# Router's logits from loaded router columns in four column tiles of the array; the routed down stage with both weight parts in one moving run

## The chip, the cores and the metric

The kernel runs on one core of a Trainium2 chip. The metric is the device time of one execution in microseconds. Engines by their names in the profile: PE is TensorE (PEld its weight loads), DVE is VectorE, ACT is ScalarE, POOL is GpSimd, SP is SyncE.

## What is computed

2048 token numbers pick rows of a codebook, which go through a two-layer network; two minimal GRU layers and a mixture of experts are added, each behind a layer norm. Cut to the last part, where the change lies:

```python
def geglu(x, w1, w2, w3):
    return jax.nn.gelu(x @ w1, approximate=False) * (x @ w2) @ w3
shared = geglu(xf, w1s, w2s, w3s)          # xf: 2048 x 256, inner width 1024
logits = xf @ Wg                           # Wg: 256 x 8
idx = jnp.argmax(logits, axis=-1)
for e in range(N_EXPERTS):                 # 8
    y = geglu(xf, W1[e], W2[e], W3[e])
    final = final + jnp.where((idx == e)[:, None], y, 0.0)
return (shared + final)
```

## The kernel before

Everything is float32. To use the faster float32r products each operand is split into a high and a low part, and `mm3` (L247 to L251) makes one product out of three: high by high, high by low, low by high. The 2048 rows are 16 tiles of 128 rows, in four blocks (b = 0 to 3) of four tiles. The order of each engine is written by hand.

The first part of the program is one loop over chunks c = 0 to 55 on every engine. Chunks 0 to 31 are the token network, chunks 32 to 55 the shared expert, eight chunks to a block; a chunk has an up product (12 moving runs of 512 columns) and, two chunks later, a down product (12 runs of 256, `chunk_down`). Tables by chunk number (`X2T`, `LOG`, `ST`, `UNIT` and their `_END` forms) say after which chunk the other steps of a block are slotted in, so that PE has a long product to run while DVE and ACT prepare the next step. Names without `_END` stand before the chunk's `chunk_down`, those with it behind.

For the router, `x2_transposes(b)` puts the normalised block, transposed, into banks 6 and 7 of PSUM; ACT copies it to `xlT`; `router_logits(b)` (L582 to L590) multiplies with the 8 columns of `wgs`. Here the stationary operand is a 128 x 128 piece of `xlT`, the moving operand the 8 columns: 4 tiles x 2 halves of the 256 inner columns = 8 products, results side by side in 32 columns of bank 6 (`FLIP`). DVE's `take_logits` copies them to `logits` and raises `logits_taken`, for which the next user of the bank waits: `x1_transposes(3)` for block 0, `state_transposes(3)` (L555 to L568) for block 1, `x2_transposes(3)` for block 2, and `choose_experts` (DVE) for block 3. Then `rank_products` (PE) and `place_experts` (DVE) count the rows of each expert and give each row a place.

In the second part rows are sorted by expert into 20 tiles in this run (16 full ones and the remainders). Per tile i PE runs `g_transposes(i - 1)`, `up_half` twice (24 runs of 512), `row_transposes(i + 1)` and `down(i - 1)`: for each of 8 inner pieces one `mm3` with a piece of `gTp` stationary and 256 columns of `w_slots` moving, the high parts of the weights at `slot + o`, the low parts `PART` elements behind. DVE gates the halves (L1282), splits the next expert's weights where a tile brings a new expert (L1301, three times), copies the result to `y_row` (`take_routed`, L1324) and splits `gTp`; POOL stores `y_row` to its tokens. The third part finishes the shared expert.

Of the kernel before, what the change touches and what calls it, by code (L numbers as in the profile page):

```python
# [5 lines left out]
P = 128  # L6
ALU = mybir.AluOpType
# [12 lines left out]
def build(nc, idx, codebook, tok_w1, tok_b1, tok_w2, tok_b2, gru_wz, gru_bz, gru_wh, gru_bh,  # L20
# [45 lines left out]
    LOG = {43: 3}  # L66
    LOG_END = {31: 0, 38: 1, 41: 2}
# [13 lines left out]
    with ExitStack() as ctx:  # L81
# [28 lines left out]
        r_rows = region(17)  # L110
# [60 lines left out]
        wgs = small("wgs", [P, KD, EXPERTS])  # L171
# [63 lines left out]
        logit_ps = sem("logit_ps"); logits_taken = sem("logits_taken"); onehot_steps = sem("onehot_steps"); onehot_done = sem("onehot_done")  # L235
# [44 lines left out]
        def _(sp):  # L280
# [5 lines left out]
            sp.dma_start(wgs[:], wg).then_inc(small_land, 16)  # L286
# [148 lines left out]
        def _(pe):  # L435
# [145 lines left out]
            def router_logits(b):  # L581

                pe.wait_ge(xl_act, 2 * b + 2)
                if b == 0:
                    pe.wait_ge(small_land, 64)
                pe.wait_ge(xb_lo, 2 * b + 2)
                for i in range(BT):
                    for k in range(KD):
                        last = pe.matmul(ps[:, FLIP, i * EXPERTS:(i + 1) * EXPERTS], xlT[:, k, i * P:(i + 1) * P],  # L589
                                         wgs[:, k, :], start=(k == 0), stop=(k == KD - 1))  # L590
                last.then_inc(logit_ps, 1)

# [31 lines left out]
            for c in range(AHEAD):  # L624
                if c < MLP:
                    early_down = c % HC == 0 and c > 0
                    if early_down:
                        chunk_down(c - LAG, 0)
                    mlp_up(c)
                else:  # L630
                    early_down = False
                    shared_up(c, 0)
                if c in ST:
                    state_transposes(ST[c])
                if c in X1T:
# [7 lines left out]
                if c == RANK:  # L643
                    rank_products()
                if c == ROW:
                    pe.wait_ge(router, 1)
                    row_transposes(0)
                if c in UNIT:
                    unit(UNIT[c][0])
                if c >= LAG and not early_down:  # L650
                    chunk_down(c - LAG, 0)
                if len(UNIT.get(c, ())) > 1:
                    unit(UNIT[c][1])
                if c in X1T_END:
                    x1_transposes(X1T_END[c])
                if c in ST_END:
                    state_transposes(ST_END[c])
                if c in X2T_END:
                    x2_transposes(X2T_END[c])
                if c in LOG_END:  # L660
                    router_logits(LOG_END[c])

# [11 lines left out]
            def down(i, slot):  # L674
# [21 lines left out]
            def routed_tile(i, first_downs=False):  # L696
# [13 lines left out]
                down(i - 1, ((last + 1) & 1) * SLOT)  # L710
# [24 lines left out]
            down(back - 1, EXPERTS % 2 * SLOT)  # L735
# [214 lines left out]
        def _(dve):  # L950
            dve.memset(zero_row[:, 0:D], 0.0).then_inc(zero_set, 1)
            dve.memset(ones[:], 1.0)
            dve.memset(half[:], 0.5)
# [228 lines left out]
            for c in range(AHEAD):  # L1182
# [14 lines left out]
                if c - 1 in LOG_END:  # L1197
                    take_logits(LOG_END[c - 1])
# [6 lines left out]
                if c >= MLP:  # L1205

                    shared_gated(c)
                    if c == 32:
                        row_stats(2, 1)
                        row_moments(2, 1)  # L1210
# [10 lines left out]
                    if c == 41:  # L1221
                        normalise(2, 3)
                chunk_lo(c)
# [15 lines left out]
                if c in LOG:  # L1239
                    take_logits(LOG[c])  # L1240
# [12 lines left out]
                if c == 22:  # L1253
                    row_stats(2, 0)
                    row_moments(2, 0)
                if c == 38:
                    row_stats(2, 2)
                    row_moments(2, 2)
# [8 lines left out]
                if c == 43:  # L1267
                    choose_experts()
# [51 lines left out]
            def take_routed(i, stored=None, count=1):  # L1320
# [3 lines left out]
                dve.tensor_copy(y_row[:], ps[:, 7, 0:D]).then_inc(y_taken, count)  # L1324
# [80 lines left out]
```

## Time and profile before

| | us |
|---|---|
| median of 3 runs | 500.68 (500.57 to 501.41) |
| profiled execution | 501.2 |
| its span, first to last instruction | 499.2 |
| PE busy | 491.3 (98%) |
| PEld busy | 432.7 (87%) |
| DVE busy | 319.8 (64%) |
| ACT busy | 248.6 (50%) |
| POOL busy | 70.1 (14%) |

The span is what the page divides by; the 2.0 us around it belong to the execution but to no instruction. A product on PE is recorded from its start to a modelled end, and the next starts well before that, so the price of a product is read from the distance between starts, and a gap in the stream from a start that comes late. A float32 product that is not float32r is recorded as two instructions.

### The profile page before, as it was taken

The page shows a single profiled execution, that of the slowest core. Times are in us where ns is not written, and L with a number is a line of the kernel's source. Part 1 is how long each engine was busy: PE and PEld are TensorE (multiplying, and loading weights), DVE is VectorE, ACT ScalarE, POOL GpSimd, SP SyncE. Part 2 cuts the span into 40 slices and gives each one's busy share as a digit, 9 for nine tenths or more (in the row PEclk, how much of TensorE's full clock was granted, in tenths as well). Part 3 has the DMA queues.
Part 4 walks back from the last instruction along what each step waited for, and adds up shares of the span by engine and source line. Part 5 has one row for each costly group of instructions (what it writes and reads, how often), then busy time and mean ns, then how long its engine had stood idle before and what let it go on. Part 6 is the DMA issues. An engine that isn't in the chain of part 4 may idle for free.

```text
span 499.2 us, 9287 instructions
## 1 busy us (share of the span) xinstructions
PE 491.3 (98%) x2928; PEld 432.7 (87%) x2929; DVE 319.8 (64%) x531; ACT 248.6 (50%) x378; POOL 70.1 (14%) x85
## 2 busy tenths in 40 slices
PE   8999999999999999999999999999999999999997
PEld 6898888888888888988888898898898898898886
DVE  2576778678676868757634866834857476557364
ACT  3665774574663463433434765523654457254321
POOL 4421031011011001103360001001001000101110
PEclk9999999999999999999999999999999999999999
DMA  4999010000000003000454356530546074500352
GB/s 131 369 264 230 3 42 1 0 1 1 2 1 1 1 0 142 29 0 33 137 170 106 139 224 219 194 110 32 190 162 236 21 259 135 194 32 32 108 189 84
DMA packets 22569, 52.70 MB, mean 106 GB/s; under 512 B 6064, under 2 KB 16304, under 8 KB 18576
## 3 DMA queue, kind: packets, MB, share of 16 engines
q1 hardware_dynamic: 16880, 42.39, 26.0%
q0 software_dynamic: 2640, 7.22, 4.0%
q10 hardware_dynamic: 3024, 2.75, 1.9%
q8 instruction: 16, 0.26, 0.2%
q14 instruction: 9, 0.07, 0.0%
HBM read 41.85 MB, written 10.51 MB: 105 GB/s over the span
## 4 chain that ended last, share of the span: by engine, by line
PE 92%; DVE 3%; issue 2%; ACT 1%; DMA 1%; POOL 0%; POOLq 0%; DVEq 0%
PE ps L249 28%; PE ps L251 28%; PE ps L250 27%; PE ps L689 3%; PE ps L589 1%; PE ps L607 1%; PE ps L531 1%; PE ps L578 1%; PE ps L566 1%; DMA q<-codebook_in,idx_sb 1%; DVE stats L1034 1%; POOL q L362 0%; DVE v_gate L1065 0%; ACT a_gate L828 0%; ACT t_gate L826 0%
## 5 line engine op out<-in xcount | busy, mean ns | idle before, releaser
L969 DVE TENSOR_TENSOR hT<-ps,hT 128x512 fp32r<-128x512 f32 x64 | 43.9, 686 | 40.0 <-ACT hT L768 22.3
L1301 DVE TENSOR_TENSOR w_slots<-stage,w_slots 128x2048 f32 x24 | 54.8, 2287 | 15.2 <-ACT w_slots L908 15.0
L249 PE MATMUL ps<-w_slots,xTp 128*128 (+1 forms) x160 | 64.2, 401 | 0.2
L251 PE MATMUL ps<-w_slots,xTp 128*128 (+1 forms) x160 | 62.5, 391 | 0.0
L250 PE MATMUL ps<-w_slots,xTp 128*128 (+1 forms) x160 | 62.2, 389 | 0.0
L420 POOL DMA_INDIRECT y_tokens<-y_row,row_ids x23 | 22.4, 975 | 199.2 <-DVE y_row L1324 188.4
L249 PE MATMUL ps<-w_slots,gTp 128*128 (+1 forms) x160 | 46.8, 293 | 0.0
L779 ACT ACTIVATE hT<-ps 128x512 fp32r<-128x512 f32 x32 | 19.1, 598 | 53.0 <-DVE ps L975 48.9
L251 PE MATMUL ps<-w_slots,gTp 128*128 (+1 forms) x160 | 45.3, 283 | 0.0
L250 PE MATMUL ps<-w_slots,gTp 128*128 (+1 forms) x160 | 45.2, 283 | 0.0
L1282 DVE TENSOR_TENSOR g_buf<-ps,gelu_buf 128x512 f32<-128x512 f32 x40 | 26.8, 685 | 28.2 <-PE ps L251 28.2
L908 ACT ACTIVATE w_slots<-stage 128x2048 f32 x21 | 40.3, 1917 | 3.9 <-issue 3.9
L975 DVE TENSOR_TENSOR ps<-ps,gelub 128x512 f32<-128x512 f32 x32 | 22.3, 697 | 30.8 <-PE ps L251 25.7
L766 ACT ACTIVATE ps<-ps,b 128x512 f32<-128x512 f32 x32 | 21.1, 661 | 41.0 <-PE ps L251 41.0
L932 ACT ACTIVATE gTp<-ps 128x512 fp32r<-128x512 f32 x40 | 21.7, 596 | 39.0 <-PE ps L689 39.0
L924 ACT ACTIVATE gelu_buf<-ps 128x512 f32<-128x512 f32 x40 | 23.9, 598 | 29.8 <-PE ps L251 26.0
L775 ACT ACTIVATE gelub<-ps 128x512 f32<-128x512 f32 x32 | 19.2, 599 | 38.6 <-PE ps L251 35.0
L249 PE MATMUL ps<-w2p,hT 128*128 128x256 f32 x128 | 36.9, 288 | 1.4 <-DVE res L1004 1.2
L249 PE MATMUL ps<-w_slots,hT 128*128 128x256 f32 x128 | 36.5, 285 | 0.0
L251 PE MATMUL ps<-w_slots,hT 128*128 128x256 f32 x128 | 36.2, 283 | 0.0
L251 PE MATMUL ps<-w2p,hT 128*128 128x256 f32 x128 | 36.2, 283 | 0.0
L250 PE MATMUL ps<-w_slots,hT 128*128 128x256 f32 x128 | 36.2, 283 | 0.0
(181 smaller groups left out, 1279.5 us busy)
## 6 DMA issues: line engine op xcount, KB each, us to landing
stage<-ew_in SPq DMA_DIRECT2D x24, 1024.0 KB, 4.9
x_sorted<-zero_row SPq DMA_DIRECT2D x25, 128.5 KB
x_row<-x_sorted ACTq DMA_DIRECT2D x21, 128.0 KB
stage<-w1s_in SPq DMA_DIRECT2D x2, 1024.0 KB, 8.1
fetched<-y_tokens SPq DMA_DIRECT2D x4, 512.0 KB, 5.2
out_rows<-fetched SPq DMA_DIRECT2D x3, 512.0 KB, 2.8
first_stage<-tok_w_in SPq DMA_DIRECT2D x1, 1024.0 KB
first_stage<-tok_w_in SPq DMA_DIRECT2D x2, 512.0 KB
```

What stands on the lines that cost most here:

```text
L249: pe.matmul(dst, lhs_hi, rhs_hi, start=start, stop=False, skip_group_check=shares_bank)
L250: pe.matmul(dst, lhs_hi, rhs_lo, start=False, stop=False, skip_group_check=shares_bank)
L251: return pe.matmul(dst, lhs_lo, rhs_hi, start=False, stop=stop, skip_group_check=shares_bank)
L420: pool.indirect_dma_start(out=y_tokens, out_offset=bass.IndirectOffsetOnAxis(ap=row_ids[:, i:i + 1].bitcast(I32), axis=0), in_=y_row[:], i ...
L766: act.activation(bank, bank, ACT.Gelu_apprx_tanh, bias=b1[:, c % HC:c % HC + 1]).then_inc(h_gelu, 1)
L908: act.activation(w_slots[:, bass.ds((e & 1) * SLOT + c * WCH, WCH)], stage[:, c, :], ACT.Copy).then_inc(split_hi, 1)
L924: act.activation(gelu_buf[:, n, :], ps[:, 2 * n, :], ACT.Gelu).then_inc(gelu_done, 1)
L932: act.activation(gTp[:, 0, n * BT:(n + 1) * BT, :].rearrange("p c n -> p (c n)"), ps[:, 4 + n, :], ACT.Copy).then_inc(gT_hi, 1)
L969: dve.tensor_tensor(hT[:, c % RING, 1, :], ps[:, bank, :], f32(hT[:, c % RING, 0, :]), ALU.subtract).then_inc(h_lo, 1)
L975: dve.tensor_tensor(bank, bank, gelub[:], ALU.mult).then_inc(s_gated, 1)
L1282: dve.tensor_tensor(g_buf[:, n * NB:(n + 1) * NB], ps[:, 2 * n + 1, :], gelu_buf[:, n, :], ALU.mult).then_inc(g_done, 1)
L1301: dve.tensor_tensor(w_slots[:, bass.ds(to + (PART + c * WCH), WCH)], stage[:, c, :], f32(w_slots[:, bass.ds(to + c * WCH, WCH)]), ALU.subt ...
```

## The change

Logits: the operands change places. `wgs` is widened to 32 columns per half (24 of them zero) and becomes the stationary operand, 128 x 32; the 128 columns of a tile's `xlT` are the moving operand. The four tiles of a block go to the four column quarters of the array (`tile_position`) and come out in four quarters of the partitions of bank 6, transposed (expert by row). DVE copies that 128 x 128 square to SBUF (`copy_logits`), PE transposes it back (`turn_logits`), and `take_logits` picks the 32 columns. In blocks 0 and 2 the logits move ahead of the `chunk_down` of their chunk and the turn stands behind it; in block 1 the turn stands behind the next chunk's up product; in block 3 the logits stay and the turn stands behind the `chunk_down`. `choose_experts` moves from the end of chunk 43 to the start of chunk 44, `rank_products` behind the `chunk_down` of chunk 44.

Down stage: the high part of `gTp` runs once against high and low weights in one moving run of 2 x 256 columns, results in 512 columns of bank 7; the low part runs against the high weights into the first 256. `take_routed` adds the two halves.

Buffers: `r_rows` is one KiB shorter, with 96 bytes behind it, so all buffers behind it move.

```diff
-    LOG = {43: 3}
-    LOG_END = {31: 0, 38: 1, 41: 2}
+    LOG = {31: 0, 41: 2, 43: 3}
+    LOG_END = {38: 1}
+    TURN = {39: 1}
+    TURN_END = {31: 0, 41: 2, 43: 3}
...
-        r_rows = region(17)
+        r_rows = region(16)
+        place[0] += 3 * 32
...
-        wgs = small("wgs", [P, KD, EXPERTS])
+        QUARTER = P // 4
+        wgs = small("wgs", [P, KD, QUARTER])
+        logits_turned = small("logits_turned", [P, P])
...
-                for i in range(BT):
-                    for k in range(KD):
-                        last = pe.matmul(ps[:, FLIP, i * EXPERTS:(i + 1) * EXPERTS], xlT[:, k, i * P:(i + 1) * P],
-                                         wgs[:, k, :], start=(k == 0), stop=(k == KD - 1))
+                for k in range(KD):
+                    for i in range(BT):
+                        rows = slice(i * QUARTER, (i + 1) * QUARTER)
+                        last = pe.matmul(ps[rows, FLIP, 0:P], wgs[:, k, :], xlT[:, k, i * P:(i + 1) * P], start=(k == 0),
+                                         stop=(k == KD - 1), tile_position=(0, i * QUARTER))
                 last.then_inc(logit_ps, 1)
+            def turn_logits(b):
+                pe.wait_ge(logits_copied, b + 1)
+                pe.transpose(ps[:, FLIP, 0:P], logits_turned[:], ident[:]).then_inc(turned_ps, 1)
...
+            w_parts = w_slots[:].rearrange("p (s h n) -> p s h n", s=2, h=2)
...
-                    last = mm3(pe, ps[:, 7, 0:D], gTp[:, 0, c, :], gTp[:, 1, c, :],
-                               w_slots[:, bass.ds(slot + o, D)], w_slots[:, bass.ds(slot + (o + PART), D)],
-                               c == 0, c == HC - 1)
+                    pe.matmul(ps[:, 7, :].rearrange("p (h n) -> p h n", h=2), gTp[:, 0, c, :],
+                              w_parts[:, bass.ds(side, 1), :, o:o + D].rearrange("p s h n -> p (s h) n"),
+                              start=c == 0, stop=False, skip_group_check=True)
+                    last = pe.matmul(ps[:, 7, 0:D], gTp[:, 1, c, :], w_slots[:, bass.ds(side * SLOT + o, D)], start=False,
+                                     stop=c == HC - 1, skip_group_check=True)
...
+            def copy_logits(b):
+                dve.wait_ge(logit_ps, b + 1)
+                dve.tensor_copy(logits_turned[:], ps[:, FLIP, 0:P]).then_inc(logits_copied, 1)
+
             def take_logits(b):
-                dve.wait_ge(logit_ps, b + 1)
-                dve.tensor_copy(logits[:, b * BT:(b + 1) * BT, :].rearrange("p t e -> p (t e)"),
-                                ps[:, FLIP, 0:BT * EXPERTS]).then_inc(logits_taken, 1)
+                dve.wait_ge(turned_ps, b + 1)
+                dve.tensor_copy(logits[:, b * BT:(b + 1) * BT, :],
+                                ps[:, FLIP, 0:P].rearrange("p (t e) -> p t e", e=QUARTER)[:, :, 0:EXPERTS]).then_inc(logits_taken, 1)
...
-                dve.tensor_copy(y_row[:], ps[:, 7, 0:D]).then_inc(y_taken, count)
+                dve.tensor_reduce(y_row[:], ps[:, 7, :].rearrange("p (h n) -> p n h", h=2), AX, ALU.add).then_inc(y_taken, count)
```

PE in the routed tiles' loop, start of the down stage, before (ISA rows compute addresses; a row is line, operation, out<-in, shape of the result):

```order
L249 REGISTER_ALU x2
L249 ISA
L249 MATMUL ps<-w_slots,gTp 128x256
L250 ISA
L250 MATMUL ps<-w_slots,gTp 128x256
L251 MATMUL ps<-w_slots,gTp 128x256
L249 ISA
L249 MATMUL ps<-w_slots,gTp 128x256
```

and now:

```order
L701 REGISTER_ALU x2
L701 ISA
L701 MATMUL ps<-w_slots,gTp 128x512
L704 MATMUL ps<-w_slots,gTp 128x256
L701 ISA
L701 MATMUL ps<-w_slots,gTp 128x512
L704 MATMUL ps<-w_slots,gTp 128x256
```

Two products and one address stand where three products and two addresses stood.

PE in chunk 39, between the up product of that chunk (xb_first) and the down product of chunk 37 (hT), before:

```order
L249 MATMUL ps<-xb_first,w_slots 128x512
L250 MATMUL ps<-xb_first,w_slots 128x512
L251 MATMUL ps<-xb_first,w_slots 128x512
L249 MATMUL ps<-w_slots,hT 128x256
L250 MATMUL ps<-w_slots,hT 128x256
L251 MATMUL ps<-w_slots,hT 128x256
```

and now:

```order
L257 MATMUL ps<-xb_first,w_slots 128x512
L258 MATMUL ps<-xb_first,w_slots 128x512
L259 MATMUL ps<-xb_first,w_slots 128x512
L605 MATMUL ps<-ident,logits_turned 128x128
L257 MATMUL ps<-w_slots,hT 128x256
L258 MATMUL ps<-w_slots,hT 128x256
```

The turn of block 1's logits stands between; twelve short products and then the state transposes of block 3 follow.

DVE from the last scan of block 3's GRU (chunk 38) to the normalising of chunk 39, with the semaphores that a row waits for, before:

```order
L1082 SCALAR_TENSOR_TENSOR hs<-a_gate,carry,v_gate 128x512 [waits carried,a_done,v_done]
L1034 BN_STATS stats<-res 128x6 [waits mv_done,state_taken]
L1034 BN_STATS stats<-res 128x6
L1034 BN_STATS stats<-res 128x6 [waits state_taken]
L1034 BN_STATS stats<-res 128x6
L1040 BN_AGGR mv<-stats 128x2 [waits bn_done] x4
L1108 COPY logits<-ps 128x32 [waits logit_ps]
L975 TENSOR_TENSOR ps<-ps,gelub 128x512 [waits sb_ps,s_gelu]
L969 TENSOR_TENSOR hT<-ps,hT 128x512 [waits h_hi]
```

and now:

```order
L1107 SCALAR_TENSOR_TENSOR hs<-a_gate,carry,v_gate 128x512 [waits carried,a_done,v_done]
L1133 COPY logits_turned<-ps 128x128 [waits logit_ps]
L1059 BN_STATS stats<-res 128x6 [waits mv_done,state_taken]
L1059 BN_STATS stats<-res 128x6
L1059 BN_STATS stats<-res 128x6 [waits state_taken]
L1059 BN_STATS stats<-res 128x6
L1065 BN_AGGR mv<-stats 128x2 [waits bn_done] x4
L1000 TENSOR_TENSOR ps<-ps,gelub 128x512 [waits sb_ps,s_gelu]
L1137 COPY logits<-ps 128x32 [waits turned_ps]
L994 TENSOR_TENSOR hT<-ps,hT 128x512 [waits h_hi]
```

A copy is new ahead of the statistics, and the copy that raises `logits_taken` stands behind the gating (L975, now L1000) and waits for the turn.

## Rows read from the trace of the kernel before

**Rows 1.** The page: span, PE's busy tenths in 40 slices, granted clock in tenths.

```profile
span 499.2 us, 9287 instructions
...
PE   8999999999999999999999999999999999999997
...
PEclk9999999999999999999999999999999999999999
```

**Rows 2.** PE's timeline in a routed tile: start, length, engine, line, operation.

```profile
303.56 0.39 PE L250 MATMUL ps<-w_slots,xTp 128*128 x1
303.79 0.39 PE L251 MATMUL ps<-w_slots,xTp 128*128 x1
...
304.36 0.28 PE L250 MATMUL ps<-w_slots,gTp 128*128 x1
304.48 0.28 PE L251 MATMUL ps<-w_slots,gTp 128*128 x1
...
307.12 1.04 PE L689 MATMUL ps<-ident,g_buf 128*128 128x128 f32 x8
```

**Rows 3.** PE's timeline, one up product of the shared expert and what follows.

```profile
227.09 0.40 PE L249 MATMUL ps<-xb_second,w_slots 128*128 128x512 f32 x1
...
229.84 0.28 PE L249 MATMUL ps<-w_slots,hT 128*128 128x256 f32 x1
229.95 0.28 PE L250 MATMUL ps<-w_slots,hT 128*128 128x256 f32 x1
```

**Rows 4.** The page's groups: line, out<-in, count, busy us, mean ns, idle before.

```profile
L249 PE MATMUL ps<-w_slots,gTp 128*128 (+1 forms) x160 | 46.8, 293 | 0.0
```

**Rows 5.** DVE's timeline around chunk 39: scan, statistics, logits, gating.

```profile
191.76 1.28 DVE L1082 TENSOR_TENSOR_SCAN hs<-a_gate,carry,v_gate 128x512 f32<-128x512 f32 x1
192.97 1.38 DVE L1034 BATCH_NORM_STATS2 stats<-res 128x6 f32<-128x256 f32 x4
...
194.54 0.16 DVE L1108 COPY logits<-ps 128x32 f32<-128x32 f32 x1
194.62 0.69 DVE L975 TENSOR_TENSOR ps<-ps,gelub 128x512 f32<-128x512 f32 x1
```

**Rows 6.** DVE's timeline in a routed tile that splits new weights.

```profile
300.40 0.42 DVE L1324 COPY y_row<-ps 128x256 f32<-128x256 f32 x1
...
304.13 1.28 DVE L1282 TENSOR_TENSOR g_buf<-ps,gelu_buf 128x512 f32<-128x512 f32 x2
```

**Rows 7.** PE's timeline, logits of block 0 and the products behind.

```profile
138.77 1.85 PE L589 MATMUL ps<-wgs,xlT 128*128 128x8 f32 x16
140.48 0.48 PE L249 MATMUL ps<-xb_first,w_slots 128*128 128x512 f32 x1
140.79 0.40 PE L250 MATMUL ps<-xb_first,w_slots 128*128 128x512 f32 x1
```

**Rows 8.** PEld's timeline, the weight loads of the same logits.

```profile
138.65 1.88 PEld L589 LDWEIGHTS ps<-wgs,xlT 128*128 128x128 f32 x16
```

**Rows 9.** PE's timeline, the rank products and the two products behind.

```profile
221.03 0.38 PE L598 MATMUL ps<-onehot,before 128*128 128x128 f32 x2
221.25 0.39 PE L599 MATMUL ps<-onehot,ones 128*128 128x128 f32 x2
221.39 0.36 PE L249 MATMUL ps<-w_slots,hT 128*128 128x256 f32 x1
221.59 0.28 PE L250 MATMUL ps<-w_slots,hT 128*128 128x256 f32 x1
```

**Rows 10.** DVE's timeline at the end of chunk 31.

```profile
139.06 0.15 DVE L1086 COPY carry<-hs 128x1 f32<-128x1 f32 x1
```

**Rows 11.** PE's timeline, logits of block 1 and the state transposes of block 3.

```profile
189.33 1.84 PE L589 MATMUL ps<-wgs,xlT 128*128 128x8 f32 x16
...
195.33 1.03 PE L566 MATMUL ps<-ident,hs 128*128 128x128 f32 x8
```

**Rows 12.** DVE's timeline at the start.

```profile
7.22 2.36 DVE L959 TENSOR_TENSOR w1p<-first_stage,w1p 128x1024 fp32r<-128x1024 f32 x2 [5.87 <-ACT w1p L754]
```

More of the change, by code:

```diff
@@ L234, in build @@
         x2_ps = sem("x2_ps"); xb_hi = sem("xb_hi"); xb_lo = sem("xb_lo"); xl_act = sem("xl_act");
-        logit_ps = sem("logit_ps"); logits_taken = sem("logits_taken"); onehot_steps = sem("onehot_steps"); onehot_done = sem("onehot_done")
+        logit_ps = sem("logit_ps"); logits_copied = sem("logits_copied"); turned_ps = sem("turned_ps"); logits_taken = sem("logits_taken"); onehot_steps = sem("onehot_steps"); onehot_done = sem("onehot_done")
         rank_ps = sem("rank_ps"); router = sem("router"); placed = sem("placed"); routed = sem("routed"); scattered = sem("scattered")
@@ L285, in _ @@
             sp.dma_start(bh[:], gru_bh).then_inc(small_land, 16)
-            sp.dma_start(wgs[:], wg).then_inc(small_land, 16)
+            sp.dma_start(wgs[:, :, 0:EXPERTS], wg).then_inc(small_land, 16)
             w2v = tok_w2.rearrange("p k n -> p (k n)")
@@ L642, in _ @@
                     q_transposes(QT[c])
-                if c == RANK:
-                    rank_products()
                 if c == ROW:
@@ L647, in _ @@
                     row_transposes(0)
+                if c in TURN:
+                    turn_logits(TURN[c])
                 if c in UNIT:
@@ L661, in _ @@
                     router_logits(LOG_END[c])
+                if c in TURN_END:
+                    turn_logits(TURN_END[c])
+                if c == RANK:
+                    rank_products()
             def up_half(i, slot, n):
@@ L672, in up_half, with down @@
                     last.then_inc(done, 1)
-            def down(i, slot):
+            w_parts = w_slots[:].rearrange("p (s h n) -> p s h n", s=2, h=2)
+            def down(i, side):
                 for c in range(HC):
@@ L709, in routed_tile @@
                 pe.wait_ge(split_lo, last * 3 + 6)
-                down(i - 1, ((last + 1) & 1) * SLOT)
+                down(i - 1, (last + 1) & 1)
             chunk_down(AHEAD - 2, 0)
@@ L734, in _ @@
             pe.wait_ge(split_lo, 3 * SPLITS)
-            down(back - 1, EXPERTS % 2 * SLOT)
+            down(back - 1, EXPERTS % 2)
             shared_up(AHEAD + 1, SLOT)
@@ L952, in _ @@
             dve.memset(ones[:], 1.0)
+            dve.memset(wgs[:, :, EXPERTS:QUARTER], 0.0)
             dve.memset(half[:], 0.5)
@@ L1196, in _ @@
                     state_rows(3)
-                if c - 1 in LOG_END:
-                    take_logits(LOG_END[c - 1])
+                if c - 1 in TURN_END:
+                    take_logits(TURN_END[c - 1])
+                if c == RANK:
+                    choose_experts()
                 if c % HC == LAG + 1 and HC < c < MLP + HC:
@@ L1207, in _ @@
                     shared_gated(c)
+                    if c in LOG:
+                        copy_logits(LOG[c])
+                    if c in TURN:
+                        take_logits(TURN[c])
                     if c == 32:
@@ L1222, in _ @@
                         normalise(2, 3)
+                elif c in LOG:
+                    copy_logits(LOG[c])
                 chunk_lo(c)
@@ L1238, in _ @@
                     x1_split_lo(X1T[c])
-                if c in LOG:
-                    take_logits(LOG[c])
                 if c in H0:
@@ L1255, in _ @@
                     row_moments(2, 0)
+                if c in LOG_END:
+                    copy_logits(LOG_END[c])
                 if c == 38:
@@ L1266, in _ @@
                     split_piece_lo(n)
-                if c == 43:
-                    choose_experts()
                 if c == RANK:
```

## The prediction

> **What bounds the kernel now.** I read the page first: TensorE is busy in nine tenths or more of nearly every one of the 40 slices, at a granted clock of nine tenths or more throughout (the upper of its two levels, 2.4 GHz), over a span of 499.2 us [rows 1]. A busy TensorE need not be a full one, so the next view is its timeline, where the distance from one start to the next is the price. In a routed tile a product with 512 moving columns starts every 0.23 us and one with 256 every 0.12 us; the last 23 products of a down stage take 307.12 - 304.36 = 2.76 us, 0.120 each, and the transposes follow without a gap [rows 2]. In the shared stage twelve products of 512 take 229.84 - 227.09 = 2.75 us, 0.229 each [rows 3]. So TensorE is a packed stream: a term counts fully if it shortens that stream, and work of the other engines counts only where it makes the stream wait. The profiled execution took 501.2 us, 2.0 more than its span; the median of the runs is 500.68 us. I work out a difference and take it off both.
>
> **Part one, the routed down stage.** The page counts 160 groups of three products (weights w_slots, stationary gTp), so 20 tiles of 8 [rows 4]. Now the high part of gTp runs once against both weight parts, 512 columns, and the low part once against 256. The columns stay 768; one product in three goes. A group costs 3 x 0.120 = 0.360 us. No row shows 512 and 256 in turn. Bounds: with 512 at 0.229 and 256 at 0.120 the pair is 0.349; the first 256 behind a 512 is followed after only 0.11 [rows 3], which gives 0.227 + 0.110 = 0.337. I take 0.347, near the upper end: 0.013 x 160 = **2.1 us less**, bounds 1.8 and 3.7. Below that, nothing is gained if the jump between the two halves of the moving run costs what the dropped product saved (a rival below).
>
> VectorE pays for it: the copy of 256 columns into y_row, 0.42 us [rows 6], becomes a sum over 512. A pass of 512 elements takes 0.69 [rows 5], so +0.27 us a tile. In a tile that also splits new weights, y_row starts at 300.40 and the gating, whose result TensorE transposes, ends at 304.13 + 1.28 = 305.41 [rows 6]; the transposes begin at 307.12 [rows 2]. Cover is 1.7 us, so the cost is nothing; without cover it would be 0.27 x 20 = 5.4 us. GpSimd's store of y_row starts as much later, in a period of 9.4 us a tile.
>
> **Part two, the logits.** Today each of the four blocks runs 8 products with 128 stationary columns for 8 moving ones; the trace records two passes for each, 16. They last from 138.77 to the second product behind them at 140.79, less that product's 0.23: **1.79 us a block** [rows 7]. The weight loads set this: 16 in 1.88 us, over 0.11 apart [rows 8]. After the change the stationary side has 32 columns, the moving side 128, and four such products stand side by side. A pass with 128 moving f32 columns costs 0.11: the four of the rank products take 0.36 and 0.08 on the product behind them [rows 9]. No row shows products side by side. Bounds for 16 passes: if all four run at once, 4 x 0.109 = 0.44 us; if none does, 16 x 0.109 = 1.74. The two passes of one product share their columns, so one must follow the other; if instructions start in order, only the second pass of one product runs beside the first of the next, which leaves 9 slots of 0.109 = 0.98. I take that. Then the array changes its division on the way in and out. A product's record is 0.16 longer than its slot (0.39 against 0.23 [rows 2]) and an unhidden load 0.112 to 0.118, so one change costs 0 to 0.27 us; I take the middle, 0.135. Together 0.98 + 0.27 = **1.25 us**, and 0.11 for the transpose that turns the logits back.
>
> Between products of the whole array the stream passes from long to short at no loss [rows 3]. The Trainium skill, "TensorEngine Tiling (Array Packing)", Key Properties, speaks against the change here: a change of tiling mode, not merely of tile, drains TensorE. By that rule both changes would cost 0.27 and the sum would lose 0.8 us; the trace of before has no such change and cannot say.
>
> A block thus gains 1.79 - 1.25 - 0.11 = 0.43, if TensorE does not wait for the copy that VectorE now makes ahead of the transpose. In three blocks twelve products stand between. In the first, the logits would begin 12 x 0.12 us earlier, at 137.3, and the turn at 140.0; VectorE reaches the copy behind the row at 139.06 + 0.15 and ends it by 139.5 [rows 10]. The third and fourth are alike: the copy waits for the logits, then takes 0.3 of 1.4 us. Gain: 3 x 0.43 = 1.3 us.
>
> **The second block goes the other way.** Its logits start at 189.33 and the state transposes (L566) at 195.33 [rows 11]; these reuse the bank and wait for logits_taken. VectorE is busy in a chain anchored ahead of the logits: scan at 191.76, statistics from 192.97, logits copied at 194.54, gating from 194.62 [rows 5]. The new copy of 128 columns (0.28 by the 0.16 for 32 and 0.42 for 256, a slot of 0.20) goes in at 192.97, and the final copy moves behind the gating; only these transposes wait for it. So gating starts at 194.54 + 0.20 = 194.74, ends 195.43, and the final copy ends at about 195.55. TensorE would arrive at 195.33 - 0.43 = 194.90, waits some 0.65 us, and restarts with an unhidden load: **0.3 us later than before** instead of 0.43 earlier. Bounds: 0.2 to 0.4. The turn itself, due at 189.33 + 1.25 + 2.75 = 193.3, just meets the copy's end at 193.25.
>
> At nothing I cost the filling of wgs with zeros (VectorE is waiting for its first weight split, 5.87 us [rows 12]), the wider spread of the wg load, the rank products behind instead of ahead of twelve short products (VectorE reads them only after its own gating and split), the later start of the expert choice, and the shift of the buffers behind r_rows. If the last were wrong, every product reading xb_first or xTp would be slower at once.
>
> Sum: 2.1 + 1.3 - 0.3 = **3.1 us less**. The span goes to 496.1, the profiled execution to 498.1, the median to 497.6 us.
>
> **The rivals.** *All four at once.* A block costs 0.44 + 0.27 = 0.71: 3 x 0.97 - 0.3 = 2.6, with part one 4.7: 496.0 us. For it speaks that the code runs over the four tiles innermost; against it, two passes on the same columns. The Trainium skill, "TensorE: Matmul & The Clock Gate", Part 3, gives a packed span as one product plus about 4 ns per further tile, which is this rival.
>
> *No overlap.* 16 x 0.109 + 0.27 = 2.0, to 2.3 with loads partly in the open, against a break-even of 1.79 - 0.11 = 1.68: each of four blocks loses 0.3 to 0.6, so 1.3 to 2.5 us, and part one is given back: 499.9 to 501.1, about 500.5 us.
>
> *Slower.* Each pass waits for its own load and then streams: 16 x (0.109 + 0.112) + 0.27 = 3.8 us a block, 4 x (3.8 - 1.68) = 8.5 lost, 6.4 net: 507 us. It decides from 1.68 + 2.1/4 = 2.2 us a block on; at 2.5 the kernel is 1.2 us slower. Against it: loads run beside the stream everywhere else.
>
> *The down stage gains nothing.* If a pair costs 0.360, only the logits' 1.0 is left: 499.7 us. The columns are the same in number, so all rests on 0.013 us a group.
>
> **How the numbers follow.** Chances: forecast 0.47, all at once 0.17, no overlap 0.20, slower 0.09, no gain below 0.07. The range 495.4 to 500.9 takes in the larger gain of part one beside the full overlap, and the no-overlap case; it leaves out the slower one and its neighbours. A measurement can tell about 0.2%, 1.0 us: faster by more means below 499.7. Forecast and full overlap lie there, with a little of the others: 0.68. Within: most of no overlap and of no gain below, 0.21. Slower: 0.11.
>
> **What would show it.** In the profile after: down groups of 0.347 us in the timeline and some 2 us less between the first and last routed tile; logits blocks of 1.25 us whose starts lie closer than 0.109 apart on average; one new wait of about 0.65 us of the L566 transposes for VectorE's copy of the logits in the second block, and none in the other three; y_row at 0.69 us with no TensorE wait behind it. The prediction is wrong if starts inside a logits block keep a distance of 0.11 or more, if the products right before and after it show gaps beyond 0.27, or if the pairs come at 0.36.

## The result, and the profile after

| | before | after |
|---|---|---|
| median, 20 runs each | 500.64 us | 499.54 us (498.39 to 500.47) |
| ratio, 95% interval | | 0.9978 (0.9972 to 0.9984) |
| profiled execution, its span | 501.2, 499.2 us | 500.47, 498.5 us |

The change makes the kernel faster by 1.1 us; the forecast was 3.1. The page of the changed kernel still shows a packed TensorE at the upper level of its clock, as [rows 1] did:

```profile
span 498.5 us, 8828 instructions
...
PE   8999999999999999999999999999999999999997
...
PEclk9999999999999999999999999999999999999999
```

PE's timeline of the changed kernel in a routed tile (start, length, engine, line, operation): ten up products with xTp, then the new down stage.

```profile
300.42 0.39 PE L259 MATMUL ps<-w_slots,xTp 128*128 x1
...
302.52 0.40 PE L259 MATMUL ps<-w_slots,xTp 128*128 x1
302.76 0.38 PE L621 MATMUL ps<-ident,x_row 128*128 128x128 f32 x2
302.89 0.48 PE L701 MATMUL ps<-w_slots,gTp 128*128 x1
303.21 0.28 PE L704 MATMUL ps<-w_slots,gTp 128*128 x1
303.32 0.40 PE L701 MATMUL ps<-w_slots,gTp 128*128 x1
303.56 0.28 PE L704 MATMUL ps<-w_slots,gTp 128*128 x1
303.68 0.39 PE L701 MATMUL ps<-w_slots,gTp 128*128 x1
```

A pair on 512 and 256 columns takes 303.68 - 303.32 = 0.36 here; the median of the 160 pairs is 0.347 (0.360 for a group of three before). With the gaps between the stages the distances between starts sum to 57.29 us over all pairs, against 59.69 for the 160 groups of three. But the up products above it, which the change does not touch, stand (302.76 - 300.42) / 10 = 0.234 us apart, where [rows 2] shows 0.23 and the median of all 480 was 0.227. Summed over the 480 products with xTp, the distances grew from 111.11 to 114.11 us. That is the first sign of where the gain went. The costliest groups of the lines view (shapes kept apart; count | busy us, mean ns | idle before), first of the kernel before, then of the changed one, say the same; these products are recorded some 6 ns longer, while those on 256 columns are as before:

```profile
L249 PE MATMUL ps<-w_slots,xTp 128*128 x152 | 61.0, 401 | 0.1
L250 PE MATMUL ps<-w_slots,xTp 128*128 x152 | 59.1, 389 | 0.0
L250 PE MATMUL ps<-w_slots,hT 128*128 128x256 f32 x128 | 36.2, 283 | 0.0
```

```profile
L257 PE MATMUL ps<-w_slots,xTp 128*128 x152 | 61.8, 407 | 0.2 <-issue 0.2
L258 PE MATMUL ps<-w_slots,xTp 128*128 x152 | 60.3, 396 | 0.0
L258 PE MATMUL ps<-w_slots,hT 128*128 128x256 f32 x128 | 36.2, 283 | 0.0
```

The logits of block 0, PE's timeline of the changed kernel, against [rows 7]:

```profile
137.28 0.39 PE L259 MATMUL ps<-qTp,w1p 128*128 128x512 f32 x1
137.60 0.64 PE L599 MATMUL ps<-xlT,wgs 128*32 128x128 f32 x16
138.17 0.39 PE L257 MATMUL ps<-w2p,hT 128*128 128x256 f32 x1
138.40 0.28 PE L258 MATMUL ps<-w2p,hT 128*128 128x256 f32 x1
...
139.71 0.27 PE L605 MATMUL ps<-ident,logits_turned 128*128 128x128 f32 x1
139.74 0.48 PE L257 MATMUL ps<-xb_first,w_slots 128*128 128x512 f32 x1
140.06 0.39 PE L258 MATMUL ps<-xb_first,w_slots 128*128 128x512 f32 x1
```

They are due at 137.28 + 0.23 = 137.51 and cost until 138.40 - 0.12 = 138.28: 0.77 us instead of 1.79. The sixteen single records behind the row start in fours, 7 ns apart within a four, and the fours start 0.134, 0.109 and 0.109 us after one another: four passes run at once. The turn costs 140.06 - 0.23 - 139.71 = 0.12. In block 1, against [rows 11]:

```profile
189.11 0.64 PE L599 MATMUL ps<-xlT,wgs 128*32 128x128 f32 x16
...
192.98 0.33 PE L605 MATMUL ps<-ident,logits_turned 128*128 128x128 f32 x1 [0.23 <-DVE logits_turned L1133]
...
195.34 0.74 PE L574 MATMUL ps<-ident,hs 128*128 128x128 f32 x5 [0.61 <-DVE logits L1137]
```

The transposes of hs (L574, L566 before; five of the eight fall into this window) come 6.23 us after the start of the logits, where it was 195.33 - 189.33 = 6.00: the new wait for VectorE's copy is there, 0.61 us, and the turn waits 0.23 for the copy ahead of it. No product of PE waits for these copies in the other three blocks. VectorE's sum in the down stage, by the lines view of the changed kernel, is 0.69 us each, and no product of PE waits for it:

```profile
L1359 DVE TENSOR_REDUCE y_row<-ps 128x256 f32<-128x512 f32 x20 | 13.8, 688 | 18.4 <-PE ps L704 18.4
```

### The profile page after: what moved, and what is told of

Same layout as the page of the kernel before. It is cut to its first block, busy times and chain, and to the rows that moved or that the text cites. A ratio compares the mean times of both kernels' runs of the same rounds, so it can differ in the third digit from the quotient of the medians.

```text
span 498.5 us, 8828 instructions
## 1 busy us (share of the span) xinstructions
PE 490.2 (98%) x2772; PEld 419.0 (84%) x2773; DVE 326.0 (65%) x536; ACT 248.6 (50%) x378; POOL 70.3 (14%) x85
## 4 chain that ended last, share of the span: by engine, by line
PE 90%; DVE 4%; ACT 2%; issue 2%; DMA 1%; POOL 0%; POOLq 0%; DVEq 0%; ACTq 0%
PE ps L257 24%; PE ps L259 24%; PE ps L258 23%; PE ps L701 7%; PE ps L704 4%; PE ps L713 3%; PE ps L621 1%; DVE stats L1059 1%; DMA q<-codebook_in,idx_sb 1%; PE ps L539 1%; PE ps L574 1%; PE ps L586 1%; DVE v_gate L1090 1%; ACT a_gate L852 1%; ACT t_gate L850 1%
## 5 line engine op out<-in xcount | busy, mean ns | idle before, releaser
L257 PE MATMUL ps<-w_slots,xTp 128*128 (+1 forms) x160 | 65.1, 407 | 0.3 <-issue 0.2
L258 PE MATMUL ps<-w_slots,xTp 128*128 (+1 forms) x160 | 63.4, 396 | 0.0
L259 PE MATMUL ps<-w_slots,xTp 128*128 (+1 forms) x160 | 63.4, 396 | 0.0
L701 PE MATMUL ps<-w_slots,gTp 128*128 (+1 forms) x160 | 58.1, 402 | 0.0
L704 PE MATMUL ps<-w_slots,gTp 128*128 (+1 forms) x160 | 44.8, 280 | 0.0
L1000 DVE TENSOR_TENSOR ps<-ps,gelub 128x512 f32<-128x512 f32 x32 | 22.3, 697 | 27.9 <-PE ps L259 23.1
L257 PE MATMUL ps<-w2p,hT 128*128 128x256 f32 x128 | 37.0, 289 | 1.3 <-DVE res L1029 1.2
L257 PE MATMUL ps<-w_slots,hT 128*128 128x256 f32 x128 | 36.6, 286 | 0.0
L259 PEld LDWEIGHTS ps<-w_slots,xTp 128*128 128x128 f32 x160 | 30.1, 188 | 7.3
L259 PE MATMUL ps<-w_slots,hT 128*128 128x256 f32 x128 | 36.2, 283 | 0.0
L259 PE MATMUL ps<-w2p,hT 128*128 128x256 f32 x128 | 36.2, 283 | 0.0
L258 PE MATMUL ps<-w2p,hT 128*128 128x256 f32 x128 | 36.2, 283 | 0.0
```

Of the source, the lines that this page charges most:

```text
L257: pe.matmul(dst, lhs_hi, rhs_hi, start=start, stop=False, skip_group_check=shares_bank)
L258: pe.matmul(dst, lhs_hi, rhs_lo, start=False, stop=False, skip_group_check=shares_bank)
L259: return pe.matmul(dst, lhs_lo, rhs_hi, start=False, stop=stop, skip_group_check=shares_bank)
L701: pe.matmul(ps[:, 7, :].rearrange("p (h n) -> p h n", h=2), gTp[:, 0, c, :], w_parts[:, bass.ds(side, 1), :, o:o + D].rearrange("p s h n - ...
L704: last = pe.matmul(ps[:, 7, 0:D], gTp[:, 1, c, :], w_slots[:, bass.ds(side * SLOT + o, D)], start=False, stop=c == HC - 1, skip_group_chec ...
L1000: dve.tensor_tensor(bank, bank, gelub[:], ALU.mult).then_inc(s_gated, 1)
```

## The experiments

The profiled runs reach the first product with xh between 49.3 and 51.9 us, as their first loads come in. So beside the medians I use the **stretch** from the start of that product (51.41 us before, 51.51 after) to the start of the last product (495.88, 495.15), in which PE hardly waits: 444.47 us before, 443.64 after. The last column is the sum of the distances from each product with xTp to the next start. The sets of runs were taken with the kernel before beside them, at medians from 500.65 to 501.39 us, so medians of different sets are compared by their ratio.

| kernel | median us | ratio to before (95%) | stretch us | xTp us |
|---|---|---|---|---|
| e4_down_only | 498.68 | 0.9959 (0.9944 to 0.9974) | 442.65 | 111.20 |
| e2_before_off32 | 504.35 | 1.0065 (1.0050 to 1.0081) | 447.89 | 113.56 |
| e3_logits_pad128 | 501.43 | 1.0011 (1.0000 to 1.0022) | 445.42 | 113.47 |
| e1_pad128 | 499.23 | 0.9970 (0.9960 to 0.9981) | 443.11 | 113.39 |
| f1_old_places | 497.30 | 0.9924 (0.9907 to 0.9942) | 440.31 | 111.23 |
| f2_pad256 | 496.08 | 0.9900 (0.9879 to 0.9920) | 440.32 | 111.23 |
| f4_off512 | 497.37 | 0.9927 (0.9909 to 0.9945) | 440.21 | 111.24 |
| f3_before_all_off32 | 500.94 | 1.0000 (0.9987 to 1.0012) | 444.65 | 111.12 |
| g1_xTp_off32 | 499.17 | 0.9957 (0.9940 to 0.9973) | 442.27 | 113.71 |
| g2_slots_off32 | 503.47 | 1.0047 (1.0030 to 1.0064) | 447.43 | 113.62 |
| g3_take_first | 496.40 | 0.9895 (0.9878 to 0.9911) | 439.79 | 111.54 |
| g4_tile_outer | 496.39 | 0.9902 (0.9885 to 0.9918) | 440.29 | 111.30 |
| h1_ring | 494.53 | 0.9881 (0.9861 to 0.9901) | 438.65 | 111.25 |
| h2_hi_off | 495.68 | 0.9902 (0.9875 to 0.9929) | 440.32 | 111.49 |
| h3_lo_off | 497.26 | 0.9924 (0.9903 to 0.9946) | 440.61 | 111.52 |

### Is it the buffers' place or the new operations?

```diff
 # e4_down_only, on the kernel before
-                    last = mm3(pe, ps[:, 7, 0:D], gTp[:, 0, c, :], gTp[:, 1, c, :],
...
+                    pe.matmul(ps[:, 7, :].rearrange("p (h n) -> p h n", h=2), gTp[:, 0, c, :],
...
+                    last = pe.matmul(ps[:, 7, 0:D], gTp[:, 1, c, :], w_slots[:, bass.ds(side * SLOT + o, D)], start=False,
 # e2_before_off32, on the kernel before
         r_rows = region(17)
+        place[0] += 32
```

> The kernel before with the change's new down stage alone (two products, of 512 and 256 columns, and the sum of two halves on VectorE); buffers lie as before. The forecast's term: 160 pairs of 0.347 instead of 0.360 us, 2.1 us less, and the sum hidden: 498.5 us (498.2 to 498.9). Were the slower products of the changed kernel an effect of this stage (theory T: the sum on VectorE or the full bank slows the products that run beside it), it would be 3 to 4 us above that, 501.5 us or more, and the slots of xTp would be 114 us here too.

> The kernel before with one line added: 32 bytes are left free behind r_rows, so that every buffer placed behind it begins 32 bytes off a multiple of 64; nothing of the change is in it. Theory P (placement): the products with xTp take 3.0 us more, those with xb_first and xb_last 0.7 and 0.4 us more, as in the changed kernel: 500.6 + 4.0 = 504.6 us (503.8 to 505.2). Theory T (something else in the change slows the products): 500.6 us, no difference.

The down stage alone gives 2.1 us in the median and 1.8 in the stretch and leaves xTp as it was. Thirty-two bytes behind r_rows, with nothing of the change, cost 3.6 and 3.4 us, and the lines view of that kernel shows the same 6 ns (389 before):

```profile
L251 PE MATMUL ps<-w_slots,xTp 128*128 x152 | 60.1, 395 | 0.0
```

So the place slows the products with xTp, not the new operations. What in the place does it, my first theory had wrong:

```diff
 # e1_pad128, on the changed kernel; e3_logits_pad128 has the old down stage as well
-        place[0] += 3 * 32
+        place[0] += 128
```

> The changed kernel with one number altered: 128 bytes instead of 96 are set aside behind r_rows, so that xTp, xb_first, xb_last, xlT, ident and the other buffers placed behind it begin on a multiple of 64 bytes again, as they did in the kernel before; order and operations are the same. Theory P (placement): TensorE's products read the operands that lie 32 bytes off such a multiple more slowly; the start-to-start slots of the products with xTp (111.1 us before, 114.1 us in the changed kernel), xb_first (22.75, 23.50) and xb_last (22.06, 22.45) go back to those of before, and so does most of what the rest gave back: 3.0 + 0.7 + 0.4 and some small change, 4.0 us in all, so 499.5 - 4.0 = 495.5 us (495.0 to 496.5), with a slot of xTp of 0.227 us instead of 0.234. Theory T: the slower products come from something else in the change (the down stage's sum on VectorE, the 512 columns of a bank, the four-in-one logits): then the time stays at 499.5 us (499.0 to 500.0) and the slots of xTp stay at 114 us.

> The change's logits part alone (four row tiles side by side, then a turn), with the old down stage of three products of 256 and the old copy of y_row, and with 128 bytes behind r_rows so that no operand is shifted against 64 bytes. By the slots of the changed kernel's trace (four passes of a k start together, a block 0.77 us instead of 1.79, a turn 0.2 us with its gaps, one of the four blocks later by 0.2 to 0.3 us behind the copy of the logits) this is 3 x 0.85 - 0.25 = 2.3 us less: 498.3 us (497.8 to 498.8). The forecast's own term for this part (a block of 1.25 us, a gain of 1.0 us in all) would give 499.6 us. Were the cost of the change in this part rather than in the placement (theory T), 502 us or more.

Both missed. The buffers begin at multiples of 128 bytes again, and xTp stays slow. As e4 and e2 exclude the operations, the unit of 64 bytes fell, not the place.

### Address or distance, and by which unit?

```diff
 # f1_old_places: both wider buffers in free bytes behind zero_row, all others where before has them
-        place[0] += 3 * 32
+        place[0] += 128
+        wgs = small("wgs", [P, KD, P // 4])
+        place[0] += 128
+        logits_turned = small("logits_turned", [P, P])
 # f2_pad256
-        place[0] += 3 * 32
+        place[0] += 256
 # f4_off512: as f1, but logits_turned among the small buffers, so r_xl lies 512 lower
 # f3_before_all_off32, on the kernel before
-        place = [17 * 1024]
+        place = [17 * 1024 + 32]
```

> The whole change, with every buffer of the kernel before at the address that it had there: the two new or grown buffers (wgs and logits_turned, 768 bytes together) lie in the 956 bytes that nobody uses behind zero_row, and r_xl begins 17 KiB behind r_rows again. The 128 bytes of the first experiment restored a multiple of 64 and of 128 and the time did not come back (499.2 us, slots of xTp 113.4 us), while 32 bytes put into the kernel before cost it 3.6 us (slots of xTp 113.6 us). Theory P2 (placement, but not by 64 or 128 bytes): all slots go back to those of before, 499.5 - 3.6 = 495.9 us (495.2 to 496.4). Theory T2 (the change slows the products by its own operations, and the 32 bytes in the kernel before were another effect of like size): 499.3 us, xTp slots 113 us or more.

> The changed kernel with 256 bytes set aside behind r_rows instead of 96, so that xTp, xb_first, xb_last and the rest begin on multiples of 256 bytes (256 behind a multiple of 1024). Theory A (the start address of the operand matters, by a unit of 256 bytes or less): 495.9 us and xTp slots of 111.2 us. Theory A with a larger unit, or theory R (the distance to the other operands, which lie on multiples of 1024, matters): 499.3 us and xTp slots of 113.4 us, as with 96 and 128 bytes.

> The changed kernel with r_xl and all that follows 512 bytes below the place of before (on a multiple of 512, not of 1024); wgs lies in the free bytes behind zero_row, logits_turned among the small buffers. Theory A with a unit of 512 bytes, which is the length of one row of one weight of xTp: 495.9 us, xTp slots 111.2 us. A unit of 1024 or more, or theory R: 499.3 us, xTp slots 113.4 us.

> The kernel before with the start of the whole layout moved by 32 bytes: every buffer lies 32 bytes off its place, and the distances between all of them are as before. Theory R (distances between operands matter): 500.7 us, xTp slots 111.1 us. Theory A (the address itself matters): at least the 504.4 us of the experiment that moved only the buffers behind r_rows, and more, since the other weights and moving operands (qTp, xh, hT, gTp, w_slots) are off their multiples as well: some 3% of the slots of every product of 512 columns, 505 to 512 us.

With all of before's places the stretch is 440.31 us, 3.3 less than the changed kernel's. Displacements by multiples of 256 bytes give the same; 32, 96 and 128 do not. And moving everything by 32 costs nothing: an address 32 bytes off is as good as any, and it is the **distance between buffers** that counts, modulo 256 bytes as far as these runs go. By the sums, the 3.3 us are 2.9 on xTp (114.11 against 111.23), 0.3 on xb_first and 0.4 on xb_last, less 0.3 that the pairs of the down stage took less. The medians of f1 and f2 differ by 1.2 us at the same stretch; the difference lies ahead of the first product with xh (51.81 against 50.56 us), while the first loads come in, and why is left open.

### Which distance?

```diff
 # g1_xTp_off32, as f1 with wgs and logits_turned packed
-        x_row = at("x_row", [P, D], F32, r_xl)
-        y_row = at("y_row", [P, D], F32, r_xl + K)
-        xTp = at("xTp", [P, 2, KD, P], F32R, r_xl + 2 * K)
+        x_row = at("x_row", [P, D], F32, r_xl - 32)
+        y_row = at("y_row", [P, D], F32, r_xl + K - 32)
+        xTp = at("xTp", [P, 2, KD, P], F32R, r_xl + 2 * K - 32)
 # g2_slots_off32, on the kernel before
-        place = [17 * 1024]
+        place = [17 * 1024 + 32]
         r_slots = region(96)
+        place[0] += 224
...
         r_rows = region(17)
+        place[0] -= 256
```

> The whole change with the buffers of before in their old places, except that xTp (and x_row and y_row beside it) begins 32 bytes lower; xb_first, xb_last and all others stay at a distance from w_slots that is a multiple of 256 bytes. The runs so far: moving everything by 32 bytes changes nothing, moving only what lies behind r_rows by 32, 96 or 128 bytes costs 3.3 us between the first product with xh and the last product, by 256 or 512 bytes nothing. Theory R1 (the pair that TensorE reads together decides: the weights xTp for the next product and the moving columns of w_slots): the 480 products with xTp take 2.3 to 3.0 us more here alone (slots of 113.5 to 114.2 us instead of 111.2), xb_first and xb_last stay at 23.2 and 22.06; from the first product with xTp to the last of all 225.5 to 226.2 us instead of 223.1. Theory R2 (it is another buffer behind r_rows, such as ident, gelub or the small ones, or an engine that writes next to xTp): xTp stays at 111.2.

> The kernel before with the region of the weights (w_slots, and w1p, w2p, gruw in it) alone at another distance: it begins 32 bytes later and every other buffer 256 bytes later (first 96 KiB region moved by 32, the rest by 256; what lies behind r_rows stays at its place). Theory R1 (the distance between weights and moving columns of one product, in units of 256 bytes): now nearly every product on 512 columns reads such a pair, w1p with qTp (47.0 us), gruw with xh (44.3), w_slots with the four xb (89.1) and with xTp (111.1), 291 us of slots, of which 2 to 2.5% is 6 to 7 us, and what the products on 256 columns (w2p and w_slots with hT, w_slots with gTp, 153 us) lose comes on top, 0 to 4 us: 507 to 511 us. Theory R2 (only the buffers behind r_rows have the effect): 500.8 us. Were only xTp's weights affected, 503.5 us.

In the products with xTp, xTp is the stationary operand and 512 columns of w_slots the moving one; in those with xb it is w_slots that is stationary. xTp alone: its products take 113.71 us and xb_last stays at 22.09, so R1. The stretch grew by 2.0 us, less than the 2.5 of the xTp sums, as the pairs of the down stage took 0.3 less. The weights' region alone: xTp +2.5 us, gruw +1.1 and 0.36 to 0.41 for each xb, as expected in kind and in size for xTp, but the whole was far below 507. Two things that I had not expected explain most of it. The products of w1p with qTp lost nothing (47.03 us before, 46.43 here, waits included; medians 0.231 and 0.232). They mostly run six in a row, and by the distances from start to start the first five of a row are no faster at a good distance: in the kernel before, a row with xb_third goes 0.233, 0.236, 0.229, 0.232, 0.231 and only then stays at 0.227 (medians by place in the row), where g2's stays between 0.231 and 0.236 from the first to the last. The lines view of g2 shows the other; products on 256 columns, with the same new distance, became **faster** (283 ns before), and so did the loads of their weights (191 before):

```profile
L252 PE MATMUL ps<-w_slots,xTp 128*128 x152 | 60.0, 395 | 0.0
L252 PE MATMUL ps<-w_slots,hT 128*128 128x256 f32 x128 | 35.7, 279 | 0.0
```

```profile
L252 PEld LDWEIGHTS ps<-w_slots,hT 128*128 128x128 f32 x128 | 24.1, 188 | 1.1
```

I had expected a loss of 0 to 4 us there; the sums fell by 0.95 (w2p with hT), 0.93 (w_slots with hT) and 1.22 us (gTp). Of the distances tried, the better one for 256 columns is not that for 512.

### Two steps of the change by themselves

```diff
 # g3_take_first, on f2_pad256
+                    if c in TURN:
+                        take_logits(TURN[c])
                     shared_gated(c)
...
-                    if c in TURN:
-                        take_logits(TURN[c])
 # g4_tile_outer, on f2_pad256
-                for k in range(KD):
-                    for i in range(BT):
+                for i in range(BT):
+                    for k in range(KD):
```

> The changed kernel with 256 bytes behind r_rows (496.1 us) and one step moved: in chunk 39 VectorE takes the turned logits of block 1 out of their bank before it gates the chunk's bank instead of after. Theory W (TensorE's eight transposes of hs of chunk 39, which need that bank, wait for this copy behind the gating, 0.61 us in the changed kernel's trace): that wait falls to 0.2 us or less and the stretch from the first product with xh to the last product falls from 440.3 to 439.9 us, so 495.7 us. Rival G (the gating that now comes later holds up its own readers): the wait moves to a product that needs the gated bank, and the stretch stays at 440.3 us or grows by up to 0.3.

> The changed kernel with 256 bytes behind r_rows (496.1 us) and the two loops of the logits exchanged: all passes of one row tile stand together, and the next tile follows, instead of four tiles in turn for each half of the model width. Products and results are the same. Theory O (passes in different quarters of the array run together, passes in the same quarter one after the other, and the order of issue is kept): four passes of a tile stand behind each other at 0.107 us each, and only the last of one tile overlaps the first of the next, so a block starts its 16 passes over 13 x 0.107 = 1.4 us instead of 0.46; 0.9 us more for each of four blocks, 3.6 us in all: 499.7 us. Rival (the queue lets a pass in a free quarter go ahead of one that waits): starts as close as now and 496.1 us.

In g3 the transposes start without a wait and the stretch falls by 0.5 us; the later gating holds up nobody on PE. That is too little to show in the medians (0.9895 against 0.9900 of before).

```profile
194.22 1.06 PE L574 MATMUL ps<-ident,hs 128*128 128x128 f32 x8
```

In g4 theory O fell: the block lasts no longer (137.51 - 136.92 = 0.59 us against 0.57), and the passes again start in fours, some 13 ns apart within a four. So either PE does not start these passes in the order in which the code issues them, or passes in one quarter of the array do run beside each other; the trace does not name the quarter of a pass, and which it is stays open.

```profile
136.92 0.67 PE L599 MATMUL ps<-xlT,wgs 128*32 128x128 f32 x16
137.51 0.39 PE L257 MATMUL ps<-w2p,hT 128*128 128x256 f32 x1
```

### A distance for each pair

```diff
 # h1_ring, on f2_pad256, with g3's step
-        r_ring = region(12)
...
-        place[0] += 256
+        place[0] += 224
+        b1 = small("b1", [P, HC])
...
         r_gelub = region(2)
+        place[0] += 224
+        r_ring = region(12)
 # h2_hi_off, on f2_pad256 (h3_lo_off: offsets 8 * K and 12 * K + 224)
-        gTp = at("gTp", [P, 2, HC, P], F32R, r_rows + 8 * K)
+        gTp_hi = at("gTp_hi", [P, HC, P], F32R, r_rows + 12 * K + 224)
+        gTp_lo = at("gTp_lo", [P, HC, P], F32R, r_rows + 8 * K)
```

> The changed kernel with 256 bytes behind r_rows, VectorE's copy of block 1's logits ahead of the gating, and hT (r_ring) moved behind r_gelub, 224 bytes behind a multiple of 256, so that w_slots and w2p stand 32 bytes ahead of it as they did when the weights' region alone was moved; xTp, xb, qTp and xh stay at multiples of 256 from the weights. Theory R1 (each pair of weights and moving columns has its own distance, and products on 256 columns gain from 32 bytes where products on 512 lose): the 128 x 3 products of w2p with hT and as many of w_slots with hT take 0.1188 us instead of 0.1212, 0.93 us less for each, and all others stay: from the first product with xh to the last 439.8 - 1.4 = 438.4 us (some of the first ones lie ahead of it), 494.6 us in all. Rival S (the gain of the products on 256 columns came from the weights' region or its DMAs, not from the pair): 439.8 and 496.3 us, unchanged.

> The changed kernel with 256 bytes behind r_rows and the two parts of gTp as two buffers: the low part (weights of the product on 256 columns) at a multiple of 256 bytes, the high part (weights of the product on 512) 224 bytes behind one, that is, w_slots 32 ahead of it. The pair takes 0.347 us now. Theory N (what collides is the load of the next product's weights with the moving columns of the running product): the low part is loaded beside the product on 512 columns and stays at its best distance, the high part beside the one on 256 columns, which gains 0.0025 us: 160 x 0.0025 = 0.4 us less, 495.7 us. Theory O (a product collides with its own weights' load): the product on 512 columns loses 0.005 to 0.0065 us, 0.8 to 1.0 us more, 497.0 us. If neither pair matters for gTp: 496.1 us.

> The mirror image: the high part of gTp at a multiple of 256 bytes, the low part 224 bytes behind one. Theory N (the next product's weights beside the running product's columns): the low part, 32 bytes off, is loaded beside the product on 512 columns, which loses 0.005 to 0.0065 us, 0.8 to 1.0 us more, 497.0 us. Theory O (a product's own weights): the product on 256 columns gains 0.0025 us, 0.4 us less, 495.7 us.

h1 came out as R1 has it: stretch 438.65 (438.4 expected, 439.79 in g3), w2p with hT 45.97 instead of 46.80 us and w_slots with hT 45.78 instead of 46.71 in g3, xTp at 111.25 (111.23 in f2). At 0.9881 (0.9861 to 0.9901) it has the lowest ratio, 1.2% below the kernel before; its interval overlaps those of f2 and g3, and the stretch is what sets it apart. The lines view of h1:

```profile
L259 PE MATMUL ps<-w_slots,xTp 128*128 x152 | 59.2, 389 | 0.0
L259 PE MATMUL ps<-w_slots,hT 128*128 128x256 f32 x128 | 35.8, 280 | 0.0
```

h2 and h3 don't decide. The 160 pairs take 57.38 and 57.71 us against 57.61 in f2, but 57.28 to 57.66 in g1, g3, g4 and h1 as well, where gTp lies a multiple of 256 bytes from w_slots as in f2. The stretches move by 0.0 and +0.3; theory N had -0.4 and +0.8 to 1.0, theory O the reverse. The product on 256 columns in the pair was already as fast in f2 (a median of 0.117 us from start to start) as g2's became. Whether a product meets its own weights' load or the next one's stays open.

## Why the prediction was wrong

By the stretches, the down stage gave 444.47 - 442.65 = 1.8 us, the logits 442.65 - 440.31 = 2.3 us, and the shifted buffers took back 443.64 - 440.31 = 3.3 us; 0.8 us are left, 1.1 in the median. The split between the two parts is good to half a microsecond: behind 128 bytes the down stage is worth 445.42 - 443.11 = 2.3 (e3, e1) and not 1.8.

- **The step that failed** is the last entry under "at nothing", "the shift of the buffers behind r_rows". It costs 3.3 us, more than the whole forecast. The condition that stood beside it, "every product reading xb_first or xTp would be slower at once", is what the profile shows. r_rows went from 17 KiB to 16 KiB and 96 bytes, so xTp and xb moved against w_slots by 928 bytes, no multiple of 256. f1 (all of it back), e2 (the cost alone) and f3 (no cost without a change of distance) show it.
- **The logits' term was mis-sized**, the other way. Of the 1.25 us a block, the 0.27 for the two changes held nearly: of the 0.77 measured, the passes take 0.134 + 3 x 0.109 = 0.46, which leaves 0.31 for the gaps ahead of them and behind. The 0.98 for the passes did not. So the rival "all four at once" was the better one (0.71 against the 0.77 measured). Of the two premises of the 0.98, that one pass of a product "must follow the other" and "if instructions start in order", at least one failed; g4 does not tell which. The Trainium skill, "TensorE: Matmul & The Clock Gate", Part 3, has a packed span of one product plus some 4 ns per tile; here the four starts lie 7 ns apart. The Trainium skill, "TensorEngine Tiling (Array Packing)", Key Properties, has a change of tiling mode drain TensorE, and the gaps of 0.31 us agree. The part came to 2.3 us instead of 1.0.
- **The down stage** held: 2.1 us forecast, 2.1 measured in the median of e4 and 1.8 in its stretch, the pair at a median of 0.347 in the changed kernel and 0.350 in e4; the sum on VectorE is hidden, at the 0.69 us taken.
- **The second block** held in the main: 0.65 us of wait forecast, 0.61 found, the transposes later by 0.2 us. The turn, forecast to just meet the end of its copy, waits 0.23 for it, as the shorter logits bring it on earlier; g3 shows that the wait of the transposes can be had back by moving one copy.
- Without the shift the change is worth 1.8 + 2.3 = 4.1 us, which gives 496.5; f1 has 497.3 and f2 496.1. That the changed kernel came as near to the forecast as it did is luck: two errors of opposite sign met, 497.6 + 3.3 for the shift - 1.3 for the logits = 499.6.

## What to carry to other kernels

An edit that resizes a buffer also moves everything laid out behind it: compare the addresses before and after as part of the change, and where TensorE is packed, compare the distances between stationary and moving operands too. Of the distances tried here, a multiple of 256 bytes was best for long rows of products on 512 float32r columns, and 32 bytes more was better for those on 256, worth 2 to 3% of a product and 1.2% of this kernel together with the change. When a gain goes missing, look in the lines view at products that the change does not touch.

## What was not expected of the hardware

- TensorE's rate hangs on the distance in SBUF between its two operands: 0.227 us from start to start for 512 columns at a multiple of 256 bytes, 0.234 at 32 or 96 bytes off and 0.232 at 128 (medians of the products with xTp); 0.120 for 256 columns at a multiple, 0.117 at 32 off (medians of those with hT). Behind products on 256 columns the 0.227 comes only from about the sixth product of a row on; the first five with xb_third take 0.229 to 0.236 at a good distance too. Moving all addresses by 32 bytes makes no difference (f3). The Trainium skill, "SBUF — State Buffer", section "SBUF: two separate sides", says that TensorE never waits on anyone at its SBUF ports; these runs show a rate that hangs on where TensorE's own two operands lie to each other, and the measurement decides. What meets what inside is not shown.
- Passes issued tile after tile started in fours all the same, a block in 0.59 us against 0.57 (g4).
